# A three-layer graph attention kernel on one core: ScalarE clears the carry bank, the two sums of a step stand apart

### Which function is being tuned?

```python
for l in range(L):
    xh = x.reshape(N, H, HD)
    Q = _typed_transform(xh, W_Q[l], node_type)
    K = _typed_transform(xh, W_K[l], node_type)
    V = _typed_transform(xh, W_V[l], node_type)
    q_dst = Q[dst]
    kt = _typed_transform(K[src], W_E[l], edge_type)
    scores = jnp.sum(q_dst * kt, axis=-1) / scale
    scores = scores * mu[l].T[edge_type]
    m = jax.ops.segment_max(scores, dst, num_segments=N)
    m = jnp.maximum(m, -1000000000.0)
    e = jnp.exp(scores - m[dst])
    s = jax.ops.segment_sum(e, dst, num_segments=N)
    w = e / (s[dst] + 1e-10)
    agg = jax.ops.segment_sum(V[src] * w[..., None], dst, num_segments=N)
    ...
```

### Which lines change?

In the edge stage:

- `gather_up` loses the product with zeros; ScalarE clears the carry bank with a copy of zeros after each `carry`, and the second product of a pair waits for that copy (`emptied`).
- `expand` is cut into two halves of two products. The first half stands between the two pairs of `gather_up`, the second half behind them.
- `weigh` becomes one VectorE instruction for the step's four visits; both pairs wait for it.
- The forward and backward carries of the softmax lie in one tile (`hand`) and go to the visits in one product instead of two; a copy of one element per row is added in `chain`.
- The factor that rescales an open block is made from one product of ones with the diagonal gap, an exponential on ScalarE from PSUM (`fade`), and a VectorE instruction with the masks `hot` and `cold` (`make_factor`); the masks are now made once, before the layers, instead of by two instructions per group. `rescale` reads the factor from SBUF instead of PSUM.

```diff
+            def empty():
+                act.copy(k.psum[:, B_BANK, 0:RW], k.zeros[:, :]).then_inc(s["emptied"], 1)
+
             def carry(p, block):
                 act.wait_ge(s["summed"], p + 1)
                 act.copy(k.sums[:, 1:, :][:, ds(block, 1), :].rearrange("p a n -> p (a n)"),
                          k.psum[:, B_BANK, 0:RW]).then_inc(s["carried"], 1)
+                act.wait_ge(s["carried"], p + 1)
+                empty()
...
             def exponents(c):
-                if c:
-                    act.wait_ge(s["gap"], c)
-                    act.activation(decay[0:H], gap[0:H], ACT.Exp, scale=-1.0).then_inc(s["decay"], 1)
...
+            def fade(c):
+                act.wait_ge(s["spread_gap"], c)
+                if c >= 2:
+                    act.wait_ge(s["factor"], c - 1)
+                act.activation(decay, k.psum[:, MISC, factor_at:factor_at + H], ACT.Exp, scale=-1.0).then_inc(s["decay"], 1)
...
             def gather_up(p, bank):
...
                 if pair == 0:
                     pe.wait_ge(s["picked"], n + 1)
-                pe.wait_ge(s["weighed"], p + 1)
+                    pe.wait_ge(s["weighed"], n + 1)
...
-                if p:
-                    pe.wait_ge(s["carried"], p)
-                pe.matmul(k.psum[:, B_BANK, 0:RW], k.zeros[0:1, 0:P], k.zeros[0:1, :], start=True, stop=True)
+                pe.wait_ge(s["emptied"], p + 1)
...
-                pe.matmul(k.psum[:, MISC, heads_at:heads_at + SC], k.sel_back[0:H, :], k.forward[0:H, SC * c:SC * c + SC],
-                          start=True, stop=True)
-                pe.matmul(k.psum[:, MISC, heads_at + SC:heads_at + 2 * SC], k.sel_back[0:H, :],
-                          backward[c % 2][0:H, 1:SC + 1], start=True, stop=True).then_inc(s["handed"], 1)
+                pe.matmul(k.psum[:, MISC, heads_at:heads_at + 2 * SC], k.sel_back[0:H, :], hand[c % 2][0:H, :, 0:SC],
+                          start=True, stop=True).then_inc(s["handed"], 1)
...
-                pe.matmul(k.psum[:, MISC, factor_at:factor_at + H], hot[0:H], diag[0:H], start=True, stop=False)
-                pe.matmul(k.psum[:, MISC, factor_at:factor_at + H], cold[0:H], k.ident[0:H, 0:H],
-                          start=False, stop=True).then_inc(s["factor"], 1)
+                pe.matmul(k.psum[:, MISC, factor_at:factor_at + H], all_ones[0:H], diag[0:H],
+                          start=True, stop=True).then_inc(s["spread_gap"], 1)
...
                     gather_up(2 * old, row[4])
                 if has and at == 2:
                     to_visits(c)
+                if n + 1 < NQ:
+                    expand(n + 1, row, 0)
                 if old >= 0:
                     gather_up(2 * old + 1, row[5])
                 if n + 1 < NQ:
-                    expand(n + 1, row)
+                    expand(n + 1, row, 1)
...
-                rows = pair_of(p)[:, :, D:KV].rearrange("p q (h d) -> p q h d", h=H)
-                dve.tensor_tensor(rows, rows, along(pair_of(p)[:, :, KV:KV + H], 3, HD), ALU.mult).then_inc(s["weighed"], 1)
+                rows = slots(n)[:, :, D:KV].rearrange("p q (h d) -> p q h d", h=H)
+                dve.tensor_tensor(rows, rows, along(slots(n)[:, :, KV:KV + H], 3, HD), ALU.mult).then_inc(s["weighed"], 1)
...
+            def make_factor(c):
+                dve.wait_ge(s["decay"], c)
+                dve.tensor_scalar(factor, decay, k.hot[:, c:c + 1], k.cold[:, c:c + 1], ALU.mult, ALU.add
+                                  ).then_inc(s["factor"], 1)
...
+                if c:
+                    dve.tensor_copy(to[:, 0, 0:1], of[:, 0, SC:SC + 1])
...
-                dve.tensor_scalar(hot[0:H], k.iota_row[0:H, :], k.first_key[0:H, c:c + 1], None,
-                                  ALU.is_equal).then_inc(s["hot"], 1)
-                dve.tensor_scalar(cold[0:H], k.iota_row[0:H, :], k.first_key[0:H, c:c + 1], None,
-                                  ALU.not_equal).then_inc(s["hot"], 1)
...
                 if old >= 0:
-                    weigh(2 * old)
-                    weigh(2 * old + 1)
+                    weigh(old)
```

More of the change, by code:

```diff
@@ L124, in _ @@
             pool.memset(k.zeros[:, :], 0.0)
+            pool.memset(k.table[:, :, D:RW], 0.0)
             pool.iota(k.iota_row[:, :], pattern=[[1, P]], base=0, channel_multiplier=0,
@@ L283, in build_visits @@
     step_f = a.take([NQ, 2])
-    with stage(nc, "runs", "cleared blocks keys differ pen edges turned steps banks rows first loaded") as (block, s):
+    ones_row = a.take([P])
+    with stage(nc, "runs", "cleared ones blocks keys differ pen edges turned steps banks rows first loaded") as (block, s):
         @block.sync
@@ L298, in _ @@
             dve.memset(k.visit_row[0:1, :, :], A_BANK).then_inc(s["cleared"], 1)
+            dve.memset(ones_row[0:1], 1.0).then_inc(s["ones"], 1)
             dve.wait_ge(s["blocks"], 16)
@@ L325, in _ @@
             dve.wait_ge(s["first"], 1)
-            dve.tensor_copy(k.first_key[0:H, :], k.psum[0:H, 4, 0:VK])
+            for to, same in ((k.hot, ALU.is_equal), (k.cold, ALU.not_equal)):
+                dve.tensor_scalar(to[:, :], k.psum[:, 4, 0:VK], k.minus_col[:, 0:1], 0.0, ALU.add, same)
         @block.tensor
@@ L336, in _ @@
                         t.then_inc(s["turned"], 1)
-            pe.matmul(k.psum[0:H, 4, 0:VK], k.ones[0:1, 0:H], k.keycol[0:1, 0:V:SC], start=True, stop=True
+            pe.wait_ge(s["ones"], 1)
+            pe.matmul(k.psum[:, 4, 0:VK], ones_row[0:1], k.keycol[0:1, 0:V:SC], start=True, stop=True
                       ).then_inc(s["first"], 1)
@@ L658, in build_edges @@
     ends, heads, enter = a.take([2, SC]), a.take([2, SC]), a.take([2])
-    backward = [a.take([SC + 1]) for _ in range(2)]
-    gap, decay, diag = a.take([1]), a.take([1]), a.take([H])
-    hot, cold = floor, a.take([P])
+    hand = [a.take([2, SC + 2]) for _ in range(2)]
+    later = [x.rearrange("p a v -> p (a v)")[:, SC + 1:2 * SC + 2] for x in hand]
+    gap, diag, decay, factor, all_ones = a.take([1]), a.take([H]), a.take([H]), a.take([H]), a.take([P])
     turned_at, ends_at, heads_at, most_at, factor_at = 0, P, P + 32, P + 64, 2 * P + 64
@@ L680, in build_edges @@
         "turned floored scanned spread chain_in chained handed masked entered forward most most_t less weights " \
-        "gap decay hot diag factor rescaled " + \
+        "gap diag spread_gap decay factor rescaled emptied " + \
         " ".join([f"kv{j}" for j in range(RING)] + [f"cols{j}" for j in range(4)])
@@ L731, in choose_t @@
                 if n >= 2:
-                    act.wait_ge(s["expanded"], n - 1)
+                    act.wait_ge(s["expanded"], 2 * n - 2)
                 act.activation(pick_t[n % 2].rearrange("p v s -> p (v s)"), away[n % 2], ACT.Relu,
@@ L776, in _ @@
                     exponents(c)
+                if n >= 11 and (n - 7) % 4 == 0 and (n - 7) // 4 < VK:
+                    fade((n - 7) // 4)
                 if old >= 0:
@@ L791, in _, with expand @@
         def _(pe):
[L792 to L796, removed]
+            def expand(n, blocks, half):
+                if half == 0:
+                    pe.wait_ge(s["pick_t"], n + 1)
+                    if n >= 2:
+                        pe.wait_ge(s["multiplied"], n - 1)
+                for q in (2 * half, 2 * half + 1):
                     t = pe.matmul(k.psum[:, 2 * (n % 2) + q // 2, (q % 2) * D:(q % 2 + 1) * D], pick_t[n % 2][:, q, :],
@@ L820, in turn_scores @@
                 if c >= 2:
-                    pe.wait_ge(s["rescaled"], c - 1)
+                    pe.wait_ge(s["decay"], c - 1)
                 pe.transpose(k.psum[:, MISC, turned_at:turned_at + P], scores[c % 2], k.ident[:, :]).then_inc(s["turned"], 1)
@@ L844, in turn_most, with spread_gap @@
                 pe.transpose(k.psum[:, MISC, most_at:most_at + P], most, k.ident[:, :]).then_inc(s["most_t"], 1)
-            def make_factor(c):
+            def spread_gap(c):
                 pe.wait_ge(s["diag"], c)
-                if c >= 2:
-                    pe.wait_ge(s["rescaled"], c - 1)
-                pe.matmul(k.psum[:, MISC, factor_at:factor_at + H], hot[0:H], diag[0:H], start=True, stop=False)
-                pe.matmul(k.psum[:, MISC, factor_at:factor_at + H], cold[0:H], k.ident[0:H, 0:H],
-                          start=False, stop=True).then_inc(s["factor"], 1)
-            pe.wait_ge(s["cleared"], 1)
+                pe.matmul(k.psum[:, MISC, factor_at:factor_at + H], all_ones[0:H], diag[0:H],
+                          start=True, stop=True).then_inc(s["spread_gap"], 1)
+            pe.wait_ge(s["cleared"], 6)
             row = loaded(mybir.EngineType.PE, 0, slice(0, 6))
@@ L876, in _ @@
                 if has and at == 3 and c:
-                    make_factor(c)
+                    spread_gap(c)
         @block.vector
@@ L881, in multiply @@
             def multiply(n):
-                dve.wait_ge(s["expanded"], n + 1)
+                dve.wait_ge(s["expanded"], 2 * n + 2)
```

(49 more changed lines are left out.)

### What did one profiled run look like?

The page is one execution under the profiler, slowest core; times in us unless marked ns, Lnnn a source line. Parts: engine busy times, 40 slices in busy tenths (PEclk is TensorE's granted clock), DMA queues, the critical chain, the costliest instruction groups (busy, mean ns, idle before and its releaser), DMA issues. The chain is left out here.

```text
span 7593.3 us, 99519 instructions
## 1 busy us (share of the span) xinstructions
PE 6402.9 (84%) x26080; PEld 4311.7 (57%) x26080; DVE 4980.7 (66%) x9969; ACT 3390.5 (45%) x8004; POOL 2869.3 (38%) x3026
## 2 busy tenths in 40 slices
PE   0678888888978888888897888888879965999999
PEld 0655555555666555555565855555546622666666
DVE  3568888884556888888554588888865576222233
ACT  0456666652235666666322566666642211222222
POOL 0256666650014666666100266666630022000000
PEclk9989999998988999999898999999989977999999
DMA  4776776650138766666101867666630021000000
GB/s 76 245 232 199 200 201 198 195 160 25 33 111 260 200 191 197 198 192 193 45 30 31 287 199 200 198 195 197 190 93 30 28 66 32 19 26 22 22 22 17
DMA packets 581514, 997.28 MB, mean 131 GB/s; under 512 B 108269, under 2 KB 415029, under 8 KB 581133
## 3 DMA queue, kind: packets, MB, share of 16 engines
q0 software_dynamic: 207120, 674.60, 30.8%
q1 hardware_dynamic: 357405, 304.36, 13.7%
q10 hardware_dynamic: 16608, 13.97, 0.6%
HBM read 834.73 MB, written 157.95 MB: 131 GB/s over the span
## 5 line engine op out<-in xcount | busy, mean ns | idle before, releaser
L716 POOL DMA_INDIRECT arena<-scratch_rows,idx_key x2496 | 2536.5, 1016 | 1281.2 <-PE psum L815 625.0
L797 PE MATMUL psum<-table,arena 128*128 x4992 | 1251.5, 396 | 87.9 <-ACT arena L733 67.1
L811 PE MATMUL psum<-arena 128*128 128x264 f32 x2496 | 874.7, 434 | 431.5 <-issue 219.4
L797 PEld LDWEIGHTS psum<-table,arena 128*128 128x128 f32 x4992 | 1002.7, 201 | 256.0 <-issue 93.7
L753 ACT COPY table<-psum 128x264 f32 x1248 | 462.3, 370 | 1183.5 <-PE psum L815 1183.4
L815 PE MATMUL psum<-arena 128*128 128x264 f32 x2496 | 953.0, 466 | 0.0
L885 DVE TENSOR_TENSOR arena<-psum,arena 128x1024 f32<-128x1024 f32 x624 | 756.1, 1212 | 252.8 <-DMA arena<-scratch_rows,idx_key 249.5
L382 POOL TENSOR_TENSOR arena<-arena 128x4 f32<-128x4 f32 x117 | 24.0, 205 | 2358.1 <-DVE arena L354 2358.1
L899 DVE TENSOR_TENSOR arena<-arena 128x512 f32<-128x512 f32 x1248 | 801.4, 682 | 0.0
L740 ACT ACTIVATE arena<-iota_row,keycol 128x128 bf16<-128x128 f32 x2496 | 789.2, 389 | 0.0
L891 DVE TENSOR_REDUCE arena<-arena 128x32 f32<-128x1024 f32 x624 | 753.0, 1207 | 5.8
(11 more groups left out here) (216 smaller groups left out, 8379.5 us busy)
## 6 DMA issues: line engine op xcount, KB each, us to landing
scratch_rows<-arena SPq DMA_DIRECT2D x294, 384.0 KB, 3.3
arena<-scratch_keyrow SPq DMA_DIRECT2D x624, 128.0 KB, 4.0
arena<-scratch_rows,idx_key POOLq DMA_INDIRECT x2496, 3.9
arena<-scratch_state SPq DMA_DIRECT2D x52, 512.0 KB, 3.8
scratch_state<-arena SPq DMA_DIRECT2D x39, 512.0 KB, 2.9
arena<-scratch_state POOLq DMA_DIRECT2D x147, 128.0 KB, 3.5
arena<-in_x SPq DMA_DIRECT2D x1, 6656.0 KB, 21.5
scratch_xn<-arena ACTq DMA_DIRECT2D x13, 512.0 KB, 3.1
```

The costliest lines, as they stand in the source:

```text
L716: pool.indirect_dma_start(out=slots(n)[:, q, 0:KV], out_offset=None, in_=dram.rows, in_offset=bass.IndirectOffsetOnAxis(ap=k.idx_key[:, m: ...
L797: t = pe.matmul(k.psum[:, 2 * (n % 2) + q // 2, (q % 2) * D:(q % 2 + 1) * D], pick_t[n % 2][:, q, :], k.queries[:, ds(blocks[q], 1), :].re ...
L811: pe.matmul(k.psum[:, A_BANK + pair, 0:RW], pick[n % 2][:, 2 * pair, :], rows[:, 0], start=True, stop=True)
```

### What were the times without the change?

| | us |
|---|---|
| median of 3 runs | 7615.97 |
| lowest, highest | 7612.28, 7629.97 |
| the profiled execution: its own time | 7595.04 |
| its span in the trace | 7593.3 |
| PE busy / PE weight load busy | 6402.9 / 4311.7 |
| DVE busy | 4980.7 |
| ACT busy | 3390.5 |
| POOL busy | 2869.3 |

### What happened to the run time?

Run time went up by 2.2%.

The change made the kernel slower: 7773.25 us median (7768.25 to 7780.17, 4 runs) against 7614.12 us (4 runs of the kernel before), a ratio of 1.0215 with a 95% interval of 1.0181 to 1.0249. The three edge stages alone account for it: in the profiled executions they grew from 1296.7, 1311.8 and 1303.4 us to 1370.9, 1357.1 and 1361.5 us (first gather to last addition), together 177.6 of the 178.3 us by which the span grew. (The medians differ by 159 us.)

The account below looks back on a forecast made before the run. The prediction took VectorE's list and the ring of gathers to set the edge step in turns. It added 125 us for later slot release, took off up to 50 us, and summed to +75 us: 7690 us, 8 times in 10 between 7540 and 7790.

Parts of the forecast that it names:

- the ring: Edge stage: the loop of GpSimd's gathers through the slots, said to take turns with VectorE's list at setting the 6 us step.
- a loop over two steps: Edge stage: a slot's later release of 0.6 us was to become 0.3 us per step wherever the ring binds.
- one turn of 8.8 us: Kernel before: GpSimd starts on a slot at 806.95, its rows are there for the multiply at 815.79.
- the slot comes free some 0.6 us later: Edge stage: net delay forecast from the later first sum and half expansion, less the two products with zeros.
- the later first sum: Behind one whole weighing of about 1.2 us, the first sum was to start some 0.55 us later.
- the half expansion: Half of the expansion, now before the second pair, was priced at 1.89 / 2 = 0.95 us.
- the two products with zeros: Products leaving gather_up, put at 0.4 us each with the stalls around them, 0.8 us together.
- The sum of +75 us: Whole kernel: 125 us for the later release over 624 steps, against up to 50 us from VectorE's list.
- a third to a half of the steps: Share of edge steps said to feel the later release at once, more as it grows; counted as 0.2 us for 624 steps.
- VectorE's shorter list: Edge stage: fewer masks and less weighing save about 0.08 us per step, worth up to 50 us where VectorE binds.
- ScalarE had slack for the clearing: Edge stage: ScalarE takes two more copies and waits per step, but was said to have slack.
- The way to the other side: Gathers land early enough in most steps to hide the later release; VectorE's shorter list sets the step: 7560 us; faster 0.30.

### Why was the prediction right in direction and wrong in size?

**The main cause.** The kernel became slower because the change frees each ring slot later, and in the changed kernel the ring of nine slots, not the engines' lists, sets the step of the edge stage. As averages over 540 steps (180 from the middle of each layer), a slot came free 4.84 us after the step's weighing starts, where it was 4.26 us, and the step grew from 6.04 to 6.38 us. That the ring binds is shown by a tenth slot: with it and all else of the change the same the kernel took 7291.62 us instead of 7773.25. What frees the slot later is shown by putting parts back in the changed kernel: with two weighings, each pair of sums waiting for its own, it took 7640.46 us, with the whole expansion behind the second sum 7656.16 us, with both 7428.45 us. And the single weighing added alone to the kernel before, which starts the first sum 0.55 us later, gave 7869.31 us instead of 7601.71 in the same runs. So two of the five parts do the harm, the single weighing and the order of the expansion; the other three together make the kernel faster than before, and which of them does it was not tried.

**That the ring binds, and that a loop over two steps is the way to reckon it: right.** The forecast took it from the multiply's 249.5 us of waiting for rows and one turn of 8.8 us. In the changed kernel that wait is 417.2 us, and with a tenth slot 49.7 us. The later sum also acts without the ring, which the forecast did not price: VectorE's `add` waits for the sums in its own step, 83.1 us before, 210.0 us in the changed kernel and still 121.3 us with a tenth slot. In the kernel before with the single weighing alone it waits 155.8 us, and the wait for rows is 325.3 us, less than in the changed kernel although that is faster. How much of the cost goes this second way is open.

**That the slot comes free some 0.6 us later: right by luck, from other terms.** Measured, 0.58 us. The forecast had 0.55 us for the later first sum (measured 0.39), then 0.95 us for the half expansion less 0.8 us for the two products with zeros, net 0.15 us (measured 0.18); its own terms add up to 0.7, not 0.6. And the 0.18 is not the difference of these two. In steps at the full clock the way from the first sum to the second sum's end even got shorter, 3.16 us (486 steps) to 3.05 us (408 steps). The rest is TensorE's clock: 132 of 540 steps ran at 1.2 GHz for most of that way, at 4.85 us on average, where it was 36 steps. The averages differ from the full-clock ones by 3.49 - 3.05 = 0.44 us after and 3.31 - 3.16 = 0.15 us before, so the lower clock adds some 0.3 us to the average release, half of the 0.58. The forecast had no such term. With the whole expansion behind the second sum that way is 2.92 us at the full clock, so the half expansion costs 0.13 us there and not 0.95; without it the second pair waits for ScalarE's clearing instead. Most of what the order costs came with the lower clock, in 132 steps against 59.

**The sum of +75 us: wrong, less than half of the 159 us measured; this is the step that failed.** Two of its terms were mis-sized. It turned 0.6 us of release into 0.3 us per step where the loop binds, then counted only 0.2 us because a third to a half of the steps feel it at once, 125 us; and it took off 50 us for VectorE's shorter list. The edge stages grew by 177.6 us, 0.28 us for each of 624 steps: nearly the full 0.3. Of the 102.6 us that the sum lacks against these 177.6, some 53 are the 0.2 that should have been 0.28, and 50 are the credit. The waits that the trace of the kernel before shows in a third of the steps (51 of 151 between 600 and 1500 us) are no measure of how many steps the loop binds: a step without a wait for rows follows steps that waited, and it has only the slack that their waits left it. That last sentence is a reading, the 0.28 us is the measurement. Moreover the gathers of a slot themselves got longer (four of them from 4.99 to 5.20 us), which the forecast left out.

**VectorE's shorter list, credited with 50 us: wrong.** VectorE's busy time did fall by 46 us (4980.7 to 4934.6). But it was added to a sum in which the ring binds, and while the ring binds an engine that finishes earlier only waits longer for rows. This too is a reading, since no run put the shorter list back alone. The kernel with two weighings and the whole expansion behind, at 7428.45 us, does not show such a gain either: there the slot came free after 3.83 us instead of 4.26, and the multiply still waited 203.4 us for rows.

**ScalarE had slack for the clearing: right.** Its busy time rose from 3390.5 to 3895.8 us and TensorE's second product waits for the clearing only 6.1 us in all in the changed kernel, since the half expansion covers it. With two weighings and the whole expansion behind, the wait shows, 0.62 us in the step read, and the kernel is faster all the same.

**The way to the other side**, 7560 us because the rows land early enough to hide the later release, did not happen with nine slots. With ten the rows do land early, and the time is lower than that; what the change itself is worth with ten slots is not known.

Not tried: the kernel before with a tenth slot, the three other parts one by one, and the clock's share by itself, since no run changed the clock without changing the waits.

### What carries over to other kernels?

In a ring of buffers, find the instruction that gives a buffer back and ask of each edit how much later it ends; a merge that saves an instruction can delay the first consumer by a third of its length or more (here 0.39 and 0.55 us of 1.22 us), and an order that fills one engine's gap can hold back another engine's slot. When a loop through a ring binds, price an edit by the loop over all steps, not by the steps in which a wait is seen, and credit no other engine's savings beside it: 0.3 us for each of 624 steps, 187 us, would have been close to the 177.6 us by which the edge stages grew. Before tuning such a loop, ask whether one more slot is to be had: here it was worth 482 us in the changed kernel, three times what the change cost.

### What did the runs show of the hardware?

A gather's time on GpSimd depends on what VectorE runs beside it. In the trace of the changed kernel gathers that overlap the weighing took 1.29 us on average and at times 1.9, those that do not 0.95; in the kernel before, with weighings half as long, 1.10 and 0.95. What counts is which of the two started first. In the changed kernel the 345 gathers that started before the weighing they overlap took 0.95 us; the 253 that started 0.1 to 0.4 us into it took 1.77 us on average and ended 0.82 us after its end; the 78 that started 0.9 to 1.0 us into it took 1.07 us. Gathers that overlap only the multiply, which is as long but reads one of its inputs from PSUM, took 0.95. The Trainium skill's page "SBUF — State Buffer" says under "SBUF: two separate sides" that of a VectorE operation with two SBUF inputs and a GpSimd operation that reads SBUF the one that starts first holds a shared pair of ports for its whole instruction, and the other is blocked. For a gather that starts second the trace agrees, with 1.86 us for a gather that started 0.18 us into a weighing of 1.22 us. For a weighing that starts second it shows nothing of the kind: the 345 weighings that started during a gather took 1.219 us on average, the others 1.217.

TensorE's clock made the stall worse. In the changed kernel TensorE waited 2.06 us before a first sum at 1010.97, and from 1011.50 to 1016.00 us the granted clock was 0.62; the half expansion, 1.03 us in other steps, took 1.72 us there. The 132 steps that ran mostly at the lower clock freed their slots about 1.8 us later (4.85 against 3.05 us from first sum to end of second) and with them the rows for which the loop waits two steps on. With the two weighings and the whole expansion behind put back the granted clock from 600 to 1400 us was 0.99, with a tenth slot 0.99 too, though TensorE's busy time there (615.71 and 610.49 of 800 us) is far below the 694.79 us of the kernel before at 0.97. With the two weighings alone put back it was 0.91, and again 132 steps ran mostly at the lower clock, against 29 with the expansion behind as well: the place of the half expansion goes with the clock, for a reason that no run shows.
